# All 32 gathers ahead of tile 0's low parts, half the weights' low part on GpSimd amid them, and set products one low part earlier

## The diff under test

All 32 gathers are issued before tile 0's low parts. After the 17th of them GpSimd computes the low part of the second half of layer 1's weights, which VectorE computed before; a semaphore for each half takes the place of the shared one. `products_set` moves from the head of tiles 2, 6 and 10 to the tile before, ahead of its third low part. `low_set` still stands after the first low part of the tile. SyncE's writes of tiles 9 to 15 go out one or two tiles earlier.

```diff
--- before.py
+++ after.py
@@ -62,9 +62,10 @@
 SET_AT = (2, 6, 10)
 PAIR_ROWS = HALF * PAIR_TILES
 STACK = 3 * PAIR_ROWS
-EARLY_GATHERS = 17
-LATE_GATHERS = (1, 1, 2, 2, 2, 2, 2, 2, 1)
-WRITES_AT = {8: 1, 9: 3, 10: 4, 11: 5, 12: 6, 13: 7, 14: 8, 15: 9}
+FIRST_GATHERS = 17
+EARLY_GATHERS = 32
+LATE_GATHERS = ()
+WRITES_AT = {8: 1, 9: 1, 10: 2, 11: 3, 12: 4, 13: 5, 14: 6, 15: 7}
 EARLY_WRITES = 8
 KIND_ALONE = UNIT
 KIND_LATE = UNIT + 1
@@ -173,7 +174,7 @@
         wp_high = sem("wp_high")
         wp_low = sem("wp_low")
         w1_high = sem("w1_high")
-        w1_low = sem("w1_low")
+        w1_low = [sem(f"w1_low{i}") for i in range(2)]
         xin_in = [sem(f"xin_in{t}") for t in range(SPREAD)]
         select_loaded = sem("select_loaded")
         select_ready = sem("select_ready")
@@ -342,23 +343,33 @@
                 nc.gpsimd.tensor_tensor(zql[mine, :], zq[mine, :], zqh[mine, :].bitcast(F32),
                                         ALU.subtract).then_inc(set_low, 1)
 
-            for n in range(EARLY_GATHERS):
+            def low_weights_second():
+
+                pool.wait_ge(w1_high, 2)
+                units = slice(ROUNDED_FIRST, HALVED)
+                nc.gpsimd.tensor_tensor(w1l[:, units, :], w1s[:, units, :], w1h[:, units, :].bitcast(F32),
+                                        ALU.subtract).then_inc(w1_low[1], 1)
+
+            for n in range(FIRST_GATHERS):
+                gather(n)
+            low_weights_second()
+            for n in range(FIRST_GATHERS, EARLY_GATHERS):
                 gather(n)
             for t in range(TILES):
                 late = EARLY_GATHERS + sum(LATE_GATHERS[:t])
                 late = range(late, late + sum(LATE_GATHERS[t:t + 1]))
-                if t in SET_AT:
-                    products_set(SET_AT.index(t))
                 if t:
                     low1(0, t)
+                if t in SET_AT:
+                    low_set(SET_AT.index(t))
                 for n in late[0:1]:
                     gather(n)
-                if t in SET_AT:
-                    low_set(SET_AT.index(t))
                 if t < LAST:
                     low1(1, t)
                 for n in late[1:2]:
                     gather(n)
+                if t + 1 in SET_AT:
+                    products_set(SET_AT.index(t + 1))
                 if t < LAST:
                     low1(2, t)
                 if t == 0:
@@ -611,11 +622,12 @@
         @block.vector
         def _(dve):
 
-            def low_weights(units):
-
-                dve.wait_ge(w1_high, 1 if units.start == 0 else 2)
+            def low_weights_first():
+
+                dve.wait_ge(w1_high, 1)
+                units = slice(0, ROUNDED_FIRST)
                 nc.vector.tensor_tensor(w1l[:, units, :], w1s[:, units, :], w1h[:, units, :].bitcast(F32),
-                                        ALU.subtract).then_inc(w1_low, 1)
+                                        ALU.subtract).then_inc(w1_low[0], 1)
 
             def low_stack():
 
@@ -728,12 +740,11 @@
             low_x(1)
             products_spread(0, 1)
             products_alone(0)
-            low_weights(slice(0, ROUNDED_FIRST))
+            low_weights_first()
             low_stack()
             for h in range(2):
                 products_spread(1, h)
             products_alone(1)
-            low_weights(slice(ROUNDED_FIRST, HALVED))
             for t in range(TILES):
                 if t and t + 1 < TILES:
                     products0(t + 1)
@@ -749,7 +760,8 @@
                     products_plain(t)
                 products_short(t)
                 if t == 0:
-                    dve.wait_ge(w1_low, 2)
+                    dve.wait_ge(w1_low[0], 1)
+                    dve.wait_ge(w1_low[1], 1)
                     dve.wait_ge(l0_done, 2)
                     products1(1, t)
                     low1(0, t)
@@ -902,13 +914,13 @@
                 if t:
                     layer1_low(2, t - 1)
                 if t == 0:
-                    pe.wait_ge(w1_low, 1)
+                    pe.wait_ge(w1_low[0], 1)
                 layer1_high(0, t)
                 layer1_short_high(t)
                 layer1_low(0, t)
                 layer1_short_low(t)
                 if t == 0:
-                    pe.wait_ge(w1_low, 2)
+                    pe.wait_ge(w1_low[1], 1)
                 layer1_high(1, t)
                 layer1_high(2, t)
                 if t == LAST:
```

## The program it belongs to

```python
# 32 tables of 64 columns; ids (1024, 32)
e = jnp.stack([tbl_0[ids[:, 0]], ..., tbl_31[ids[:, 31]]], axis=1)        # (1024, 32, 64)

def _cin(x, weights, biases):                                             # two layers of 128
    hidden = x
    finals = []
    for i, (w, b) in enumerate(zip(weights, biases)):
        z = jnp.einsum('bhd,bfd->bhfd', hidden, x).reshape(B, hidden.shape[1] * F, D)
        y = jax.nn.relu(jnp.einsum('bcd,oc->bod', z, w) + b[None, :, None])
        if i != n_layers - 1:
            hidden, direct = (y[:, :size // 2, :], y[:, size // 2:, :])
        else:
            direct = y
        finals.append(direct)
    return jnp.concatenate(finals, axis=1).sum(-1)                        # (1024, 192)

h = jnp.concatenate([z, dense_ctx], axis=1)
h = jnp.maximum(h @ W_top1 + b_top1, 0.0)
h = jnp.maximum(h @ W_top2 + b_top2, 0.0)
y = h @ W_top3
```

## Baseline

| | |
|---|---|
| measured time | 290.71 us (290.61 to 291.71), 3 runs |
| profiled execution: its own time, its span on the slowest core (core 3) | 290.0 us, 288.0 us |
| spans of the eight cores; mean granted TensorE clock | 281.8 to 288.0 us; 0.976 to 1.000 |
| busy: TensorE, VectorE, ScalarE, GpSimd | 264.9, 239.3, 209.9, 230.4 us |
| GpSimd: starts of the second low part of tiles 0, 1, 2, 3 | 42.76, 59.71, 76.07, 90.99 us |
| the same, tiles 5, 6, 7, 8 | 120.84, 138.36, 153.25, 168.16 us |
| the same, tiles 9, 10, 11, 14 | 182.76, 199.09, 213.67, 258.39 us |
| mean of one gather on GpSimd, 32 of them | 994 ns |
| ScalarE rounds the second half of layer 1's weights | 31.14 us, for 1.05 us |

### Profiler output for the unedited kernel

How to read it: one execution, slowest core, us unless ns; L and a number is a source line. 1 busy time by engine, 2 the same in 40 slices (tenths; PEclk the granted TensorE clock), 3 DMA queues, 4 the chain that set the end, 5 groups by cost and what they waited for, 6 DMA issues and landing times.

```text
span 288.0 us, 2947 instructions; the slowest of 8 cores (281.8 to 288.0 us)
## 1 busy us (share of the span) xinstructions
PE 264.9 (92%) x942; PEld 174.8 (61%) x942; DVE 239.3 (83%) x160; ACT 209.9 (73%) x229; POOL 230.4 (80%) x89
## 2 busy tenths in 40 slices
PE   0858797999999999999999999999999999997985
PEld 0322355485767667676658585857576767765764
DVE  0252999997999999996899998988998989895971
ACT  3041798795969696975969696959696978878433
POOL 5775008989999999999999999798979696969600
PEclk9997599999999999999999999999999999999999
DMA  6698797582178655650298483701877491000000
GB/s 141 108 270 237 228 254 189 135 262 92 32 249 274 214 183 181 184 200 0 56 356 255 138 286 94 275 27 27 308 205 208 119 270 36 0 2 0 0 0 0
DMA packets 20176, 43.91 MB, mean 152 GB/s; under 512 B 11553, under 2 KB 12210, under 8 KB 16322
## 3 DMA queue, kind: packets, MB, share of 16 engines
q1 hardware_dynamic: 17922, 40.99, 45.9%
q10 hardware_dynamic: 1216, 1.69, 2.8%
q0 software_dynamic: 1024, 1.05, 2.6%
HBM read 40.31 MB, written 2.10 MB: 147 GB/s over the span
## 4 chain that ended last, share of the span: by engine, by line
POOL 31%; issue 29%; DVE 16%; PE 11%; ACT 9%; DMA 2%; DVEq 0%; ACTq 0%; POOLq 0%
POOL zl L314 24%; DVE z L700 7%; POOL rows L305 4%; PE y L799 4%; ACT topA L493 4%; DVE zcl L694 3%; DVE topA L688 3%; ACT zh L510 3%; DMA z<-in_w 2%; PE y L873 2%; DVE zp L677 2%; ACT y L503 1%; POOL zq L332 1%; PE topA L778 1%; POOL zql L342 1%
## 5 line engine op out<-in xcount | busy, mean ns | idle before, releaser
L314 POOL TENSOR_TENSOR zl<-z,zh 128x2048 fp32r<-128x2048 f32 (+1 forms) x45 | 189.5, 4231 | 31.3 <-ACT zh L510 31.0
L700 DVE TENSOR_TENSOR z<-topA,xrot 128x2048 f32<-128x2048 f32 (+1 forms) x48 | 100.9, 2102 | 0.3 <-PE y L808 0.3
L510 ACT ACTIVATE zh<-z 128x2048 fp32r<-128x2048 f32 (+1 forms) x48 | 84.9, 1768 | 6.7 <-DVE z L700 6.4
L861 PE MATMUL y<-zh,w1h 128*128 128x512 f32 x176 | 69.6, 395 | 2.4 <-ACT zh L510 2.3
L861 PE MATMUL y<-zh,w1l 128*128 128x512 f32 x176 | 68.7, 390 | 0.0
L493 ACT ACTIVATE topA<-y,cols 32x512 f32<-32x512 f32 (+1 forms) x96 | 62.2, 648 | 3.2 <-PE y L817 0.7
L799 PE MATMUL y<-z,w 128*128 128x512 f32 x128 | 61.7, 626 | 2.8 <-ACT xrot L526 1.9
L867 PE MATMUL y<-zl,w1h 128*128 128x512 f32 x176 | 54.1, 426 | 0.5 <-POOL zl L314 0.5
L799 PEld LDWEIGHTS y<-z,w 128*128 128x128 f32 x128 | 25.4, 201 | 29.7 <-issue 26.2
L867 PEld LDWEIGHTS y<-zl,w1h 128*128 128x128 f32 x176 | 32.8, 188 | 14.2 <-issue 7.0
L516 ACT ACTIVATE zch<-topA 128x1536 fp32r<-128x1536 f32 x16 | 23.2, 1448 | 25.1 <-DVE topA L688 25.1
(11 more groups left out here) (63 smaller groups left out, 186.5 us busy)
## 6 DMA issues: line engine op xcount, KB each, us to landing
xrot<-x_rows SPq DMA_DIRECT2D x30, 1024.0 KB, 7.3
xoth<-x_rows SPq DMA_DIRECT2D x14, 256.0 KB, 5.2
x_rows<-rows SPq DMA_DIRECT2D x31, 64.0 KB, 5.7
z<-in_w ACTq DMA_DIRECT2D x1, 768.0 KB, 6.7
zps<-zqh SPq DMA_DIRECT2D x12, 64.0 KB, 2.0
rows<-in_table,table_rows POOLq DMA_INDIRECT x32, 4.2
z<-in_w SPq DMA_DIRECT2D x1, 512.0 KB
xlow<-x_rows SPq DMA_DIRECT2D x8, 64.0 KB, 4.8
```

The lines of the kernel that those rows point to most:

```text
L314: nc.gpsimd.tensor_tensor(zl[:, i, 0:SPLITS[i], :], z[:, i, 0:SPLITS[i], :], zh[:, i, 0:SPLITS[i], :].bitcast(F32), ALU.subtract).then_inc ...
L510: nc.scalar.activation(zh[:, i, 0:SPLITS[i], :], z[:, i, 0:SPLITS[i], :], ACT.Copy).then_inc(z_high[i], 1)
L700: nc.vector.tensor_tensor(z[:, i, 0:SPLITS[i], :], hidden, x, ALU.mult).then_inc(z_made[i], 1)
L861: mm = nc.tensor.matmul(y1[:, t % 2, :], w[:, FIRST_HALVED[i] + j, :], zh[:, i, j, :], start=False, stop=False)
```

## Expected

TensorE was taken to set the pace from tile 1 on, at 14.90 us a tile, with the price paid at the start. The terms 9.2 + 2.5 - 4.5 gave about +7 us; predicted 297.5 us, range 293 to 303.

## Timing with the edit

The edit cost 1.5% of the run time.

The changed kernel takes 295.46 us (median of 4 runs, 294.26 to 297.97) against 290.66 us before: 4.8 us more. Without the execution of 297.97 us the ratio is 1.0147, 95% interval 1.0092 to 1.0201. In most executions of the experiments further down the cores of one or both dies ran at a lower mean granted clock (0.81 to 0.93), so a median stands there beside that of the kernel before taken with it, and cores at 0.95 or more are called undisturbed.

The account below looks back on a forecast made before the run.

Parts of the forecast that it names:

- TensorE sets the pace of the tiles: From tile 1 on: a plain tile takes 14.90 us with or without two gathers, though GpSimd gets 2.3 us free.
- Something comes back around the set products: Nearly all around tiles 2, 6 and 10: time lost above TensorE's pace returns, 5.0 us at most, 4.5 in the sum.
- The start costs 9.2 us by GpSimd's time: Layer 0 of tile 2: late single products end at 63.3 us instead of 54.1, so TensorE comes 9.2 us late.
- Plus 2.5 us for a slow clock: Before layer 0 of tile 2: TensorE stands idle, its clock can fall, and a slow stretch costs an estimated 2.5 us.
- The other side: Start's delay mostly hidden by TensorE's other work, full 5.0 us back: about 288 us; faster by over 0.5% had chance 0.06.

## Afterwards

### Why the prediction of 297.5 us was right, and which of its sizes were off

The forecast was 297.5 us (293 to 303), slower; measured were 295.46 us against 290.66. The mark used here is the start of layer 0's last multiplication for tile 2, which needs the single products that GpSimd makes behind tile 0's low parts.

**The main cause.** GpSimd's list holds up the low parts of tile 0. Its 32nd gather ends at 51.1 us, tile 0's second low part starts at 51.16 instead of 42.76, TensorE waits 8.70 us for it where it had not waited, and the mark moves from 54.63 to 63.11 us on the slowest core. With the gathers (and the writes that follow them) put back in their old places the kernel took 286.35 us in the one execution with all cores at a mean clock of 0.976 or more, beside 291.42 of the kernel before. With 25 gathers ahead instead of 32, the other seven amid tiles 1 to 4 and nothing else altered, the low part started at 37.2 to 43.9 us instead of 47.5 to 51.2, TensorE waited for it for at most 0.4 us, and cores at such a clock took 277.3 to 284.1 us, against 287.9 to 292.8 with 32 and 280 to 289 for the kernel before in the same batch. GpSimd does its instructions in the order of its list; the Trainium skill says in "TensorE: Matmul & The Clock Gate", section "Architectural detail: the array is 16× 32×32, not 1× 128×128", that "GPSIMD is per-Q7 strict FIFO". The trace agrees: the low part's input was rounded at 44.86 us, and five more gathers went out ahead of it.

**TensorE sets the pace of the tiles, so empty room on GpSimd does not shorten them.** Right. A tile without gathers takes 14.90 us as with them, with TensorE busy throughout, and GpSimd's busy time falls from 14.54 to 12.61 us.

**Something comes back around the set products (GpSimd makes them three times, each for four tiles), at most 5.0 us, reckoned at 4.5.** Right in kind, a little high: from the mark to the end are 229.7 instead of 233.4 us on every core, so 3.7. With the set products put back it was 232.1, so 2.4 come from their new place and 1.3 from taking the gathers out, nearly all of the latter (1.1) around the second set. The first set gave back only 0.2 us.

**The start costs 9.2 us by GpSimd's time.** The mechanism was right and the size high. On the slowest core the single products ended 7.3 us later (61.39 against 54.11). The forecast took the moment of the rounded weights, 32.2 us, from the core that was slowest before; the cores differ in this, and in the changed kernel's slowest core they were ready at 28.6. The 15 gathers behind them took 19.9 us (31.21 to 51.14) instead of 18.2, as one came every 1.25 us and one took 2.39. The forecast also read TensorE as waiting for the single products in the kernel before. It did not: its eight multiplications before the mark ran from 51.10 to 54.69 and the next multiplications began at 54.63 without a gap, 0.5 us after the products were ready. Of the 7.3 us this slack took 0.5, so 6.8 reached TensorE. In the mean of the eight cores the products ended 8.7 us later (51.0 to 59.7) and the mark moved by 9.4 us.

**Plus 2.5 us for a slow clock.** The clock did cost time, but less, as TensorE had to wait for the single products anyway for a part of the slow stretch. The clock fell to half (1.2 GHz) after the idle time, and the two groups of multiplications behind it (four with tile 0's low part, then eight for tile 2) took 2.08 and 5.59 us instead of 1.07 and 3.59, so 3.0 us more. But TensorE came to the mark only 1.72 us after the single products were ready. With eight spare multiplications in the wait the clock stayed up, the eight passes took 3.59 us, and TensorE went on 0.05 us after the products. So the clock added 1.7 us on the slowest core, and by the same reckoning, an estimate, 1.2 in the mean of the eight. The Trainium skill, "TensorE: Matmul & The Clock Gate", section "HAM oscillation — how this bites in real kernels", has the same pattern: a wait between bursts of multiplications puts the clock back, and the next burst starts slow. The trace agrees with 0.50 granted from 54 to 60 us, after no multiplication at all from 48 to 54.

The sum by what was measured on the slowest core: 6.8 + 1.7 - 3.7 = 4.8 us, against the forecast 9.2 + 2.5 - 4.5 = 7.2, which added to 290.7 gives 297.9 and not quite the 297.5 forecast. By the means of the eight cores the sum is 9.4 - 3.7 = 5.7 us. So the measured 4.8 owes something to luck in the start: the two slowest cores of the kernel before had an early wait with no local cause in the trace (6.2 and 5.9 us) and rounded the weights latest, while the slowest core of the changed kernel had no such wait.

**The other side, about 288 us, if the start's delay were hidden by other work of TensorE.** It was not hidden: there was no other work between 47.0 and 55.7 us. With 25 gathers it was, but for waits of up to 1.1 us.

### What to carry to other kernels

Idle time of an engine ahead of its first urgent work is room for so much and no more. Count what fits until the input of that work is ready, plus what the next engine can hide (here 17 gathers, the weights' low part and 8 more gathers, the last of them already 0.6 to 3.0 us past that input on seven of eight cores), and leave the rest where the engine has slack later; the seven gathers beyond cost about their full 1.25 us each on the path. When a wait ends in a slow clock, look for what else the engine waits for next before the slow stretch is added to the sum. And compare cores by a mark in the program: the time from the mark to the end was the same within 0.1 us on all eight cores, so gains of 1.3 and 2.4 us could be read from single profiles.

### What the runs showed of the hardware that was not expected

- With 32 gathers in a row and no other work of GpSimd between them, VectorE stood still for long on some cores, with nothing local to wait for, and ScalarE did little: 12.5 and 21.4 us on two cores in one kernel, up to 16.0 us at a time and 27.9 us in all on one core in another. The DMA engines were busy for most of these waits (a share of 0.54 to 1.03 in stretches of 6 us), but two of the waits lasted beyond the traffic (0.20 and 0.01 in their last part), and in both kernels the cores hit were among cores 4 to 7. On the core of the 21.4 us the profile lists no packet of the two instruction queues (q8 and q14) between 20 and 52 us. With 2.4 us of other work and 1.1 to 5.9 us of waiting after the 17th gather the profiled spans of the changed kernel were all within 287.9 to 292.8 us, but one wait of 14.1 us came on core 5 of the kernel that also had the spare multiplications. What the two engines wait for was not found, and whether the pause is what helps was not tried.
- On the slowest core of the changed kernel GpSimd's gathers went out every 1.25 us, of which 0.95 were busy, but single ones took 1.94 and 2.39 us; on that of the kernel before they went out every 1.21 us.
- The start is where cores differ: in the kernel before the mark lies anywhere from 48.40 to 54.63 us.
